# An attention and mixture-of-experts layer on one core: two tiles of attention among the set-up products, and experts with W1 and W3 as the stationary operand

## The diff under test

At the start, x is loaded into four buffers, ahead of most weights, and Wk in two halves. The statistics of four groups of eight are taken before the products of V, those of the others in the first steps of attention. The products get a new order of banks and movers, and leave banks 0 to 2 free for the scores of tiles 0 and 1, which are made, and exponentiated, between the products. The steps of tiles 0 and 1 then fall away.

In the experts the operands of the W1/W3 product are exchanged: the weights are stationary, x is streamed, and the product comes out transposed, so `ehT` and its transpose fall away. The stationary weights are copied for every block to a buffer of fixed address, W1 by ScalarE, W3 by VectorE, and `yrow` goes from ScalarE to VectorE. The W2 product runs 3 blocks behind in place of 4.

```diff
-    AT_UP, AT_HT, LAG = 1, 3, 4
+    AT_UP, LAG = 1, 3
     NH4 = 4
...
         wq_sb = big[:, 0:KC * HD].rearrange("p (k n) -> p k n", k=KC)
-        xs = big[:, KC * HD:KC * HD + TG * D].rearrange("p (t d) -> p t d", t=TG)
...
-        eh = sb("eh", [P, NH4, H])
-        ehT = sb("ehT", [P, 2, P])
+
+        eg = sb("eg", [P, 2, P])
+        eh = sb("eh", [P, NH4, P])
+
+        w_now = sb("w_now", [P, 2, 2, KC, H])
...
-        products = [("bias",)]
-        products += [("ctx", b) for b in range(B)]
+        products = [("ctx", b) for b in range(B)]
+        products += [("bias",)]
         products += [("k", j) for j in range(HP)]
...
+
+
+        mover = {q: "act" if i % 2 else "dve" for i, q in enumerate(products)}
         mover.update({("wq", j): "act" for j in range(HP)})
+        firsts = [("vo", 0, 0), ("voT", 0, 0, 0), ("vo", 1, 0), ("voT", 1, 0, 0)]
+        begins = [number[q] for q in firsts] + [len(products)]
+        for part in (1, 3):
+            for i, q in enumerate(products[begins[part]:begins[part + 1]]):
+                mover[q] = "act" if i % 3 == 0 else "dve"
+        banks = {q: number[q] % 8 for q in products[:begins[0]]}
+        for i, q in enumerate(products[begins[0]:begins[1]]):
+            banks[q] = (3, 4, 6, 7, 0, 1, 2)[i % 7] if i < 7 else (3, 4, 6, 7)[(i - 7) % 4]
+        for i, q in enumerate(products[begins[1]:]):
+            banks[q] = (3, 4, 6, 7)[(i + 1) % 4]
+
...
-            return bank(number[q] % 8)
+            return bank(banks[q])
...
+            def load_xs(g):
+                if g >= NXS:
+                    sp.wait_ge(s["ln1_stats"], (g - NXS + 1) * TG)
+                sp.dma_start(xs[g % NXS], xt[g * GT:(g + 1) * GT, :].rearrange("(t p) d -> p t d", p=P)
...
+            for half in range(2):
+                cols = slice(half * HD // 2, (half + 1) * HD // 2)
+                load_w(wk_sb[:, :, cols], Wk[:, cols], ("ld_wk", "ld_wk2")[half])
+            load_xs(0)
+            load_xs(1)
+            load_w(wq_sb, Wq, "ld_wq")
+            load_xs(2)
+            load_w(wv_sb[:, :, :], Wv, "ld_wv")
+            load_xs(3)
...
+            sp.wait_ge(s["p0_psum"], number[("ctx", B - 1)] + 1)
+            for t in range(TG):
+                load_x(0, 0, t)
+            for g in range(NXS, NG):
+                load_xs(g)
...
-            sp.wait_ge(s["ln1_ready"], 1)
-            load_experts(0, EARLY, "weights")
...
+                if isinstance(j, int) and num(j, p, t) == 2:
+                    phase0_over(sp)
+                if isinstance(j, int) and num(j, p, t) == TG:
+                    sp.wait_ge(s["ln1_ready"], 2)
+                    load_experts(0, EARLY, "weights")
...
+            norm_at, first_xT_at = [q for q in moved_by["act"] if q[0] == "a"][12], [q for q in moved_by["act"] if q[:2] == ("vo", 0)][1]
+            exps_at = [[q for q in moved_by["act"] if q[:2] == ("voT", d)][1:] for d in range(KC)]
+            more_at = [q for q in moved_by["act"] if q[:2] == ("vo", 1)][2]
...
+                if q == norm_at:
+                    norm_x(0, 0, 0)
+                    norm_x(0, 0, 1)
+                if q == first_xT_at:
+                    move_xnT(0, 0, 0)
+                for t, at in enumerate(exps_at):
+                    if q in at:
+                        c = at.index(q)
+                        if c == 0:
+                            move_xnT(0, 0, t + 1)
+                        exp_scores(0, 0, t, c * HB, min((c + 1) * HB, NH))
+                if q == more_at:
+                    norm_x(0, 0, 2)
+            move_pT(0, 0, 0)
+            norm_x(0, 0, 3)
+            phase0_over(act)
+
             def step(j, p, t):
+                if isinstance(j, int) and 0 <= num(j, p, t) < 2:
+                    return
...
+            def copy_w1(b, q, e):
+                wait(act, "eh_psum", b - 1)
+                nc.scalar.activation(w_now[:, q % 2, 0, :, :], ew[:, bass.ds(e, 1), 0:2 * D]
+                                     .rearrange("p o (k i h) -> p (o k) i h", k=KC, i=2)[:, :, 0, :], ACT.Copy).then_inc(s["w1_ready"], 1)
+
...
                 wait(act, "eh_psum", b + 1)
-                nc.scalar.activation(eg[:, q % 2, :], bank(2 + q % 2)[:, 0:H], ACT.Silu).then_inc(s["eg_ready"], 1)
+                nc.scalar.activation(eg[:, q % 2, :], bank(2 + q % 2)[:, 0:P], ACT.Silu).then_inc(s["eg_ready"], 1)
 
             def move_eo(b, q, e):
                 x = q % NX
                 wait(act, scattered[x], (b - x) * (16 // NX))
-                nc.scalar.activation(yrow[:, x:x + 1], xblk[:, x, bass.ds(e + Y_AT, 1)], ACT.Copy
-                                     ).then_inc(s["yrow_ready"], 1)
                 wait(act, "eo_psum", b + 1)
                 nc.scalar.activation(eo[:, x, :], bank(6 + q % 2)[:, 0:D], ACT.Copy,
                                      scale=xblk[:, x, bass.ds(e + W_AT, 1)]).then_inc(s["eo_ready"], 1)
 
-            turns(act, {AT_UP: silu, LAG: move_eo}, (AT_UP, LAG), ACT_TURN, packed_table(act, "column", 2, ACT_TURN))
+            turns(act, {0: copy_w1, AT_UP: silu, LAG: move_eo}, (0, AT_UP, LAG), ACT_TURN,
+                  packed_table(act, "column", 2, ACT_TURN))
...
+                dve.wait_ge(ld_xs[g % NXS], 16 * (g // NXS + 1))
                 for t in range(g * TG, (g + 1) * TG):
-                    nc.vector.bn_stats(st1[:, t, :], xs[:, t % TG, :]).then_inc(s["ln1_stats"], 1)
+                    nc.vector.bn_stats(st1[:, t, :], xs[g % NXS][:, t % TG, :]).then_inc(s["ln1_stats"], 1)
...
+            def norm1(half):
+                n0 = half * NT // 2
+                mean, var = mv1[:, n0:n0 + NT // 2, 0], mv1[:, n0:n0 + NT // 2, 1]
+                of_half, w = ln1[:, n0:n0 + NT // 2, :], nw1[:, half, :, :]
...
+            stats_at = [("k", 1), ("k", 3), ("k", 5), ("wq", 0)]
+            invert_at = [q for q in moved_by["dve"] if q[:2] == ("vo", 1)][-2]
...
+                if q == firsts[1]:
+                    maxima(0, 0, 0)
+                if q == firsts[3]:
+                    maxima(0, 0, 1)
...
+                if q == invert_at:
+                    invert(0, 0, 0)
+                if q in stats_at:
+                    stats1(stats_at.index(q))
...
+                if q == ("wq", 1):
+                    norm1(0)
+                    group_ln1(0, 0)
+                if q == ("v", HP - 1):
+                    dve.wait_ge(s["p0_psum"], number[q] + 1)
+                    nc.vector.memset(sm[:, :, HK:HKP], 0.0).then_inc(s["pad_ready"], 1)
+            group_ln1(0, 1)
+            invert(0, 0, 1)
             phase0_over(dve)
...
+                if isinstance(j, int) and 0 <= n < 2:
+                    return
...
+                    maxima(j, p, t)
+
+                if isinstance(j, int) and num(j, p) == 0:
+                    stats1(NXS + 2 * (t - 2))
+                    stats1(NXS + 2 * (t - 2) + 1)
+                if isinstance(j, int) and n == TG:
+                    norm1(1)
...
-            def move_xbT(b, q, _):
+            dve.wait_ge(s["tab_ready"], 2)
+
+            def move_block(b, q, e):
                 wait(dve, "eh_psum", b - 1)
                 wait(dve, "xbT_psum", b + 1)
                 nc.vector.tensor_copy(xbT[:, q % 2, :, :].rearrange("p k n -> p (k n)"), bank(q % 2)[:, 0:D]
                                       ).then_inc(s["xbT_sbuf"], 1)
+                nc.vector.tensor_copy(w_now[:, q % 2, 1, :, :],
+                                      ew[:, bass.ds(e, 1), 0:2 * D].rearrange("p o (k i h) -> p (o k) i h", k=KC, i=2)[:, :, 1, :]
+                                      ).then_inc(s["w3_ready"], 1)
+                x = q % NX
+                wait(dve, scattered[x], (b - x) * (16 // NX))
+                nc.vector.tensor_copy(yrow[:, x:x + 1], xblk[:, x, bass.ds(e + Y_AT, 1)]).then_inc(s["yrow_ready"], 1)
 
             def gate(b, q, _):
-                wait(dve, "ehT_psum", b + (1 - NH4))
+                wait(dve, "eo_psum", b + (1 - NH4))
                 wait(dve, "eg_ready", b + 1)
-                nc.vector.tensor_tensor(eh[:, q % NH4, :], eg[:, q % 2, :], bank(2 + q % 2)[:, H:2 * H], ALU.mult
+                nc.vector.tensor_tensor(eh[:, q % NH4, :], eg[:, q % 2, :], bank(2 + q % 2)[:, P:2 * P], ALU.mult
                                         ).then_inc(s["eh_ready"], 1)
 
-            def move_ehT(b, q, _):
-                wait(dve, "eo_psum", b - 1)
-                wait(dve, "ehT_psum", b + 1)
-                nc.vector.tensor_copy(ehT[:, q % 2, :], bank(4 + q % 2)[:, 0:P]).then_inc(s["ehT_sbuf"], 1)
-
-            turns(dve, {0: move_xbT, AT_UP: gate, AT_HT: move_ehT}, (0, AT_HT, AT_UP), NX)
+            turns(dve, {0: move_block, AT_UP: gate}, (0, AT_UP), NX, packed_table(dve, "of_w3", 2, NX))
...
+                    pe.wait_ge(s["ld_wk2" if kind == "k" and q[1] >= HP // 2 else "ld_w" + kind], 16)
...
+                if q == firsts[0]:
+                    p0_moved(pe, *[r for r in products[:begins[0]] if banks[r] == 5])
```

(141 more changed lines are left out.)

105 lines of the change are left out of this document (41 added, 64 removed).

## The computation

```python
def attention(q, k, v, ...):
    scores = jnp.einsum('bhqd,bhkd->bhqk', heads(q @ Wq + bq), heads(k @ Wk + bk))
    attn = jnp.einsum('bhqk,bhkd->bhqd', softmax(scores), heads(v @ Wv + bv))
    x = q + attn @ Wo + bo
    return gamma * (x - mean(x)) * rsqrt(var(x) + 1e-3) + beta

def moe(xf, ...):                       # xf: 4096 tokens x 256
    weights, indices = top_k(softmax(xf @ Wg), 4)
    # at most 4 * 4096 * 4 / 32 = 2048 pairs for each expert
    for e in range(32):
        y = y.at[tok].add(swiglu(xf[tok], W1[e], W2[e], W3[e]) * w)
    return y + swiglu(xf, Ws1, Ws2, Ws3)
# swiglu(x, w1, w2, w3) = silu(x @ w1) * (x @ w3) @ w2

x = x + attention(layernorm(x), ctx, ctx, ...)
x = x + moe(layernorm(x), ...)
```

## Baseline

| what | value |
|---|---|
| median of 3 runs (lowest, highest) | 861.76 us (858.88, 863.62) |
| profiled execution, and its span | 857.65 us, 855.9 us |
| busy: PE, PEld, DVE, ACT, POOL | 773.6, 588.2, 504.5, 444.8, 378.6 us |
| chain of waits from 0 to 100 us: DMA big<-in_x | 17.1% |
| a wait in that chain for the next group of x | 3.3 to 3.6 us, five times |
| experts, in the chain, for one block: four W1/W3 passes, two W2 passes, two transposes of x | 0.87, 0.43, 0.22 us |
| mean of xbT copy, ehT copy, gate (DVE) | 425, 292, 284 ns |
| mean of silu, yrow (ACT) | 278, 203 ns |
| copy of 128x256 from PSUM to xnT (ACT) | 384 ns |
| DVE operation on 128x256 within SBUF (wqT) | 349 ns |
| scatter of a block (POOL) | 971 ns |

### One profiled run, no edit

The page is one execution under the profiler, slowest core; times in us unless marked ns, Lnnn a source line. Parts: engine busy times, 40 slices in busy tenths (PEclk is TensorE's granted clock), DMA queues, the critical chain, the costliest instruction groups (busy, mean ns, idle before and its releaser), DMA issues.

```text
span 855.9 us, 17128 instructions
## 1 busy us (share of the span) xinstructions
PE 773.6 (90%) x3742; PEld 588.2 (69%) x3743; DVE 504.5 (59%) x1499; ACT 444.8 (52%) x1828; POOL 378.6 (44%) x352
## 2 busy tenths in 40 slices
PE   6876999999999999989968649999999998999995
PEld 5564677777676767767736327887778877888554
DVE  1774226484949586767755535555555554555488
ACT  2445777776776768676612103555555554555110
POOL 1001332325656564747667252555555555465200
PEclk9989999999999999999988779999999999899999
DMA  6345323324343444599478376667676665465698
GB/s 248 99 137 169 98 88 105 112 87 155 126 159 134 156 145 152 166 312 359 158 265 284 114 263 231 210 192 223 193 227 208 218 217 166 144 183 157 269 415 335
DMA packets 104454, 164.38 MB, mean 192 GB/s; under 512 B 10885, under 2 KB 87763, under 8 KB 102867
## 3 DMA queue, kind: packets, MB, share of 16 engines
q1 hardware_dynamic: 90227, 120.02, 43.1%
q0 software_dynamic: 13824, 41.96, 13.4%
q10 hardware_dynamic: 352, 1.80, 0.5%
HBM read 90.01 MB, written 78.97 MB: 197 GB/s over the span
## 4 chain that ended last, share of the span: by engine, by line
PE 69%; DVE 8%; issue 5%; ACT 4%; DMA 4%; another core or an unknown queue 4%; POOL 3%; ACTq 2%; SPq 1%; DVEq 0%; POOLq 0%
PE psum L1639 15%; PE psum L1487 14%; PE psum L1522 13%; PE psum L1394 11%; PE psum L1653 7%; PE psum L1562 4%; ACT sm L828 2%; DMA big<-in_x 2%; POOL expert_lists L672 2%; DVE big L1357 2%; PE psum L1577 2%; PE psum L1417 1%; PE psum L1472 1%; DVE st L954 1%
## 5 line engine op out<-in xcount | busy, mean ns | idle before, releaser
L710 POOL DMA_INDIRECT y_d<-sm,yrow x160 | 155.4, 971 | 135.8 <-issue 89.7
L1639 PE MATMUL psum<-big,xbT 128*128 x640 | 168.2, 386 | 4.5 <-DVE xbT L1327 4.1
L672 POOL DMA_INDIRECT expert_lists<-rows,slot x128 | 127.3, 994 | 87.2 <-DVE slot L1171 51.0
L828 ACT ACTIVATE sm<-psum,nmax 128x77 f32<-128x77 f32 x512 | 157.6, 368 | 6.2 <-DVE nmax L1188 3.7
L1487 PE MATMUL psum<-big,xnT 128*128 (+2 forms) x384 | 141.4, 517 | 9.4 <-ACT sm L828 8.8
L1522 PE MATMUL psum<-big,pT 128*128 (+1 forms) x640 | 143.6, 379 | 0.0
L1522 PEld LDWEIGHTS psum<-big,pT 128*128 128x128 f32 x640 | 119.1, 190 | 14.9
L828 ACT ACTIVATION_READ_ACCUMULATOR sm<-psum,nmax 128x1 f32 x512 | 128.0, 250 | 0.0
L688 POOL TENSOR_TENSOR sm<-sm,sinv 128x1232 f32<-128x1232 f32 x32 | 72.0, 2249 | 124.9 <-DVE sinv L1225 124.8
L1639 PEld LDWEIGHTS psum<-big,xbT 128*128 128x128 f32 x640 | 110.2, 192 | 16.6 <-issue 8.0
L1487 PEld LDWEIGHTS psum<-big,xnT 128*128 128x128 f32 x384 | 70.6, 191 | 68.4 <-issue 51.9
(11 more groups left out here) (190 smaller groups left out, 1004.0 us busy)
## 6 DMA issues: line engine op xcount, KB each, us to landing
xblk<-expert_lists SPq DMA_DIRECT2D x160, 160.0 KB
y_d<-zero SPq DMA_DIRECT2D x32, 512.0 KB
big<-y_d SPq DMA_DIRECT2D x8, 2048.0 KB, 16.0
big<-in_L_ffn_W SPq DMA_DIRECT2D x16, 320.0 KB
xin<-in_x SPq DMA_DIRECT2D x36, 128.0 KB
big<-in_x SPq DMA_DIRECT2D x8, 512.0 KB, 3.4
xres<-in_x SPq DMA_DIRECT2D x8, 512.0 KB, 5.1
x_d<-x SPq DMA_DIRECT2D x8, 512.0 KB
```

The costliest lines, as they stand in the source:

```text
L672: pool.indirect_dma_start(out=lists, out_offset=bass.IndirectOffsetOnAxis(ap=slot[:, ph, tt, k:k + 1], axis=0), in_=rows[:, ph, tt, :], in ...
L710: pool.indirect_dma_start(out=y_d, out_offset=bass.IndirectOffsetOnAxis(ap=yrow[:, q:q + 1], axis=0), in_=eo[:, q, :], in_offset=None).the ...
L828: last = nc.scalar.activation(sm[:, t % 2, h * SK:(h + 1) * SK], head_scores(h, h + 1), ACT.Exp, bias=nmax[:, t % 2, h:h + 1], accum_out=s ...
L1639: last = mm(bank(2 + q % 2)[:, 0:2 * H], xbT[:, q % 2, k, :], ew[:, bass.ds(e, 1), k * 2 * H:(k + 1) * 2 * H], start=k == 0, stop=k == KC - 1)
```

## A guess before measuring

The prediction took TensorE as the bound in both changed places, the start and the expert stage: 861.8 us minus 14 at the start minus 6 in the experts gives 842 us, range 829 to 858.

## On the chip

Slower: a run takes 2.7% more time than it did.

The changed kernel takes 884.18 us (median of 10 runs) against 862.02 us: the ratio is 1.0268, with a 95% interval from 1.0222 to 1.0315. It is slower. The profiled execution has a span of 877.0 us, against 855.9 us.

What follows compares the result with a forecast made beforehand.

Steps and rivals of the forecast that it cites:

- The start: First 110 us: four x buffers, earlier Wk and interleaved scores save 14 of TensorE's 25.1 us idle time.
- TensorE's own work per block: Expert stage: one transpose less (0.108 us), eight shorter passes cost 0.03 us; TensorE goes from 1.63 to 1.55 us.
- The step that failed: Expert stage: 1.58 us per block, 0.05 less, times 160 is 8 us; minus 2 for its start, 6 us saved.
- My rival: Experts: weight copies and register arithmetic bound ScalarE or VectorE at 1.75 us a block, 19 us lost, 867 us; slower 0.09.

Runs made afterwards that it cites:

- the old form: The changed kernel's new start with the expert stage put back whole (x stationary, second transpose, no copies): 841.86 us, ratio 0.9785 to the kernel before.

## Afterwards

### Why the prediction was wrong

- **The start: right.** I took 14 of 25.1 us of TensorE's idle time in the first 110 us as saved. 14.1 us went, the expert stage started 14.3 us sooner, and the new start alone, with the experts as before, took 841.9 us against 859.0.
- **TensorE's own work per block: right.** I worked out 1.55 us from the old columns, minus one transpose of 0.108 us, with a floor of 0.112 us for a pass with its weight load. The chain of waits shows 0.89 us for the eight W1/W3 passes, 0.43 for two W2 passes and 0.22 for two transposes of x, 1.54 us. The Trainium skill ("TensorE: Matmul & The Clock Gate", section "Back-to-back issue gap") says that the spacing of matmuls is set by both the load and the matmul, and gives about 81 ns for 128 columns. Here eight float32 passes of 128 took 0.89 us, 0.111 us each, and that decides.
- **The step that failed: that the expert stage runs at the pace of its busiest engine, so that a dropped transpose is time won.** I took 1.58 us per block and 6 us saved; the stage took 1.92 us per block and 34.9 us more. 160 blocks at their own pace are 246 us, 14 us less than the 261 us of before; the other 61 us are stops and what comes with them, where there were 11. TensorE's waits for xbT and for the copy of W1 are 47.5 us of them.
- **The main cause: without the second transpose between the W1/W3 and the W2 product, completions of TensorE's matmuls are held for about 2 us, again and again, and then come together; TensorE stops for want of xbT, which waits behind them.** The silu of a block usually starts 0.3 us after the last pass of its product has started. 33 of 160 silus had waited and started over 1 us after it, most of them 2.1 to 2.5 us, where 3 were over 1 us before; all 33 followed a recorded update of the product's semaphore by less than 0.1 us. In one stop TensorE's updates for two W1/W3 products, two W2 products and two blocks' transposes of x are all recorded within 0.27 us. Put back as an idle pass that nobody reads, with all else of the change kept, the transpose brought the kernel from 884.2 to 846.3 us and the late silus to 5. Taken away from the old form, with streamed weights and no copies, it brought that kernel from 841.9 to 870.2 us (one execution), its stage from 273.6 to 291.6 us and the late silus from 4 to 54, 32 of them directly behind an update of the product's semaphore. So neither the stationary weights nor the copies are needed for the loss.
- **The missing transpose isn't the whole condition.** With the copied weights streamed, x stationary and no second transpose the stage took 277.6 us and 12 silus were late. TensorE waited 21 us for the copies there, which slows its stream; with every W1/W3 pass twice as long no silu was late at all.
- **Part of a stop is the order on VectorE.** It gates block n-1 before it copies the next xbT, so a late silu becomes a late xbT. In one stop the silu starts at 624.59 us, the gate at 624.97 and the copy of xbT at 625.97, with 0.31 us between them for reading the table of experts, which VectorE didn't need before. No run changed this order alone. With x transposed one block further ahead and four PSUM banks for the product, the kernel took 874.2 us with 35 late silus; but there the copy of W1 still waited for the product of two blocks before, and TensorE waited 38.4 us for that copy. So it isn't shown whether more room would hide the held completions.
- **My rival, copies that make ScalarE or VectorE the bound, had the right sign and the wrong reason.** It would have given 867 us. Without any copy the stage still took 302.3 of 307.2 us, and ScalarE was busy for 1.16 of 1.92 us. In the changed kernel TensorE waited 12.0 us for the copy of W1, each time after ScalarE had waited for a product. By themselves the copies showed where fewer completions were late, as the 21 us of waits in the kernel that streamed the copied weights.
- **Two theories of mine fell on the way.** Eight short passes in the old form, its second transpose kept, brought 2 late silus and 853.8 us, so it isn't the short passes alone. The pace isn't all of it either: an idle transpose ahead of the x transposes, as slow a pace as before but no wait for the gated product, left 23 late silus and 866.1 us.

What delays a completion inside the chip is open. The Trainium skill ("Perfetto Trace Analysis", section "Tensor Engine Instruction (MATMUL, LD_WEIGHTS)") says that the profiled end of a matmul is an estimate, and that its semaphore is updated once PSUM has acknowledged all bytes. The trace agrees that the two can differ: PE's rows show the product as done by 622.45 us, the update is recorded at 624.57, and the silu that waited for it started at 624.59. No run shows what PSUM did in between. Open too is what ends the hold. In 30 of 33 cases the late silu started within 0.4 us of TensorE's last matmul before a stop, which suggests that the end of the stream lets the completions go, but no run gave TensorE a longer stream. And it is open how much of the cure is the wait of the idle transpose for the gated product, one block earlier than that of the W2 product, and how much its place in the stream; no run has that wait without a pass. In the old form the second transpose stood three blocks behind, as the W2 product of the change does, and few silus were late; so the earlier wait isn't always needed.

### What to carry to other kernels

When TensorE is the bound (98% busy from 560 to 640 us in the kernel before), a pass taken out of the loop may also have been what kept its consumers in step; before giving the pass up, try the old loop without it and the new loop with an idle one in its place. Look at when consumers start after their product, not only at PE's rows: a silu that starts 2 us after the last pass, with its engine idle, is the sign. If the trace has semaphore updates, several updates by TensorE within 0.4 us, after a silence, are the same sign. And run the halves of a double change apart: the start alone was 2.2% faster, and the experts hid that.

### What was unexpected of the hardware

- An idle 0.11 us pass per block, 17 us in all, shortened the stage from 307.2 to 275.7 us.
- Held completions don't each take the same time. At one stop six of TensorE's updates are recorded within 0.27 us: the oldest is that of a matmul that had started 2.39 us before, the newest that of one that had started 0.46 us before.
- They are fewer where the stream is slower, though its content changed with the pace in most of these pairs: 54 late silus in the old form at 1.52 us of passes per block, 4 at 1.63 with the second transpose; 33 in the changed kernel at 1.54, 23 with an idle transpose ahead of those of x, none at 2.37 with doubled passes. The granted clock was 1.00 from 520 to 720 us both before and after, so the clock has no part in the loss there.
